# Pairwise products of a recommendation kernel: triple products as half as many matmuls of 154 columns, copies on 64 partitions, and GpSimd left with gathers only

## The chip, the cores and the metric

The kernel runs on one core of a Trainium2 chip. The metric is the device time of one execution in microseconds (us). Each core has TensorE (matrix products, written to PSUM), VectorE and ScalarE (elementwise work; both read PSUM), GpSimd (slower elementwise work, and it issues the gathers) and SyncE (plain transfers), each with its own instruction queue, tied together by semaphores.

## The reference

For 512 samples, 32 embedding rows of 64 numbers are gathered and two "CIN" layers are applied, then a small perceptron. Everything is float32.

```python
e = stack([tbl_f[ids[:, f]] for f in range(32)], axis=1)      # (512, 32, 64)
def cin(X, prev, W, b):                                       # X is e in both layers
    x = einsum('bmd,bhd->bmhd', X, prev).reshape(B, m * h, d)
    return einsum('oc,bcd->bod', W, x) + b[None, :, None]     # (512, 128, 64)
x1 = cin(e, e, W0, b0); x2 = cin(e, x1, W1, b1)
h = concatenate([x1.sum(2), x2.sum(2), dense_ctx], axis=1)    # (512, 272)
h = relu(h @ W_top1 + b_top1); h = relu(h @ W_top2 + b_top2)
y = h @ W_top3
```

## The kernel before

Only sums over the 64 dimensions leave the two layers, so the kernel never forms x1. It computes, for each sample, the triple products T[m; pair] = sum over d of e[m,d] e[h,d] e[h',d] for all unordered pairs (h, h'), and multiplies them by a coefficient matrix that it builds once from W0 and W1.

**Units.** The 512 samples are 16 units of 32 samples, numbered here 0 to 15; four units are a chunk. A unit is brought in by 8 gathers on GpSimd (128 rows of 64 numbers each), transposed by TensorE (`transpose_rows`), copied by ScalarE to `xx` (`act_xx`) and, as the pair sums of the first layer, to `prod` (`act_gram`, called "gram" below). VectorE forms the pairwise products in `prod` (`products`, three instructions for each half unit). One sample's pair columns are in two halves (e = 0, 1) of 77 columns each.

**Triple products.** `t_group` multiplies 64-row by 32-column tiles of `xx` with `prod`. A unit has four groups v = 0 to 3, of 32 matmuls in the program; in the trace each is two records (two passes), so a group is 64 records and the kernel has 4096. Groups with even and odd v use different PSUM banks, so group v+2 waits for the copies of group v. `copy_t` moves each group from PSUM to `t_sb`, one instruction on 128 partitions with 616 elements: ScalarE those of even v, VectorE those of odd v.

**Coefficients.** During units 0 to 2 TensorE also multiplies the weights (`weight_products`); the results are folded by additions on t_sb (`fold_first`, `fold_second`; shifts 0 to 5 on VectorE, 6 and 7 on GpSimd in the middle of its gathers, at gather 50 of 128), then transposed and copied to `coef` (`transpose_coef`, `copy_coef`). The copies to `coef` overwrite what the fold reads, so they wait for the whole fold. GpSimd also forms two thirds of the products of the second half of unit 3.

**Order of the later units.** From unit 4 on, `step` puts on TensorE: the four groups of unit u, the transposes of unit u+2, a quarter of `cin` for the chunk before (19 or so products of 128 columns, 38 records). The transposes of unit u+2 use one PSUM bank, and so wait for the gram copies of unit u+1, which ScalarE does in the same step. After unit 15 follow a whole `cin` and the perceptron. All orders are written out by hand in the queue of each engine.

Of the kernel before, what the change touches and what calls it, by code (L numbers as in the profile page):

```python
# [24 lines left out]
M = 32  # L25
# [23 lines left out]
def build(nc, table, ids, base, w1t, w0p, w0x, w0g, cin_b, top1, top1d, top2, top3, b_top, dense, out):  # L49
# [3 lines left out]
    with ExitStack() as ctx:  # L53
# [77 lines left out]
        pool_step = sem("pool_step")  # L131
        pool_prod = sem("pool_prod")
# [16 lines left out]
        DVE_SHIFTS, POOL_SHIFTS = range(0, 6), range(6, 8)  # L149
        FOLD_AT = 6 * TILES + 2  # L150
# [33 lines left out]

        def transpose_rows(pe, q, s):
# [11 lines left out]
        def t_group(pe, q, s, v):  # L197
# [6 lines left out]
            wait(pe, t_copied[v % 2], 2 * u + v // 2)  # L204
            for n in range(GROUP // 2):
                j = (v % 2) * GROUP // 2 + n
                for k in range(2):
                    for e in range(2):
                        for r in range(2):
                            x = (SUB // 2 * g + j) * 2 * M + HALF  # L210
                            y = (4 * j + 2 * k + e) * COLS
                            last = pe.matmul(bank(TG + 2 * (v % 2) + r, n * COLS, COLS, 32 * (2 * e + k), M),  # L212
                                             xx[s % 2][D * r:D * (r + 1), x:x + M],
                                             prod[2 * (s % 2) + g][D * r:D * (r + 1), y:y + COLS],
                                             start=True, stop=True)
            last.then_inc(t_done, 1)

        def copy_t(eng, copy, q, t_at, s, v):

            u = UNITS * q + s  # L220
            if s == 0 and v < 2:
                wait(eng, t_free, q)
            eng.wait_ge(t_done, 4 * u + v + 1)
            src = at(psum, (TG + 2 * (v % 2)) * BANK, [[1, COLS], [BANK, 2], [COLS, GROUP // 2]])
            dst = at(t_sb, t_at + s * UNIT + v * GROUP // 2, [[CHUNK, COLS], [SUB, 2], [1, GROUP // 2]])
            copy(dst, src).then_inc(t_copied[v % 2], 1)  # L226

        def act_copy_t(act, q, t_at, s, v):
            copy_t(act, lambda o, i: act.activation(o, i, ACT.Copy), q, t_at, s, v)  # L229

        def dve_copy_t(dve, q, t_at, s, v):
            copy_t(dve, dve.tensor_copy, q, t_at, s, v)
# [19 lines left out]
        def products(dve, q, s, g, part=None, first=0):  # L252
# [3 lines left out]
            if part in (None, first):  # L256
# [76 lines left out]
        def transpose_coef(pe, n):  # L333
            if n == 0:
                pe.wait_ge(fold_step, 2)
            if n == HALF // 4:
                pe.wait_ge(fold_step, 3)
                pe.wait_ge(pool_step, 2)
# [8 lines left out]
        def copy_coef(eng, copy, n):  # L347
            if n == COPIER.index(COPIER[n]):
                eng.wait_ge(fold_step, 3)
                eng.wait_ge(pool_step, 2)  # L350
# [11 lines left out]
        def cin(pe, c, t_at, part):  # L362

            if part == 0:
                for p in range(2):
                    pe.wait_ge(t_copied[p], (c + 1) * UNITS * 2)
# [22 lines left out]
        def _(pool):  # L389
# [7 lines left out]
            for u in range(CHUNKS * UNITS):  # L397
# [3 lines left out]
                for n in range(TILES):  # L401
                    c = (s * TILES + n) * D
                    g = u * TILES + n
                    if g == FOLD_AT:

                        products(pool, 0, 3, 1, 0)
                        products(pool, 0, 3, 1, 1).then_inc(pool_prod, 1)
                        pool.wait_ge(u_pairs, M)
                        pool.wait_ge(u_cross, M)
                        fold_first(pool, POOL_SHIFTS, pool_step)  # L410
                        pool.wait_ge(pool_step, 1)
                        fold_second(pool, POOL_SHIFTS, pool_step)
# [5 lines left out]
        def _(pe):  # L418
# [23 lines left out]
            for v in range(4):  # L442
                if v == 2:
                    pe.wait_ge(pool_prod, 1)
# [3 lines left out]
            for n in range(V_GROUPS):  # L448
                if n == C_BANKS.index(TG):
                    pe.wait_ge(t_copied[0], UNITS * 2)  # L450
# [21 lines left out]
            pe.wait_ge(t_copied[0], CHUNKS * UNITS * 2)  # L472
# [31 lines left out]
        def _(act):  # L504
# [21 lines left out]
            for s, (x0, x1, x2, x3) in enumerate(W_PARTS):  # L526
# [4 lines left out]
                piece(pieces, 1)  # L531
                for x in range(x0, x3):
                    if x == x1:
                        act_copy_t(act, 0, 0, s, 2)
# [190 lines left out]
```

## Time and profile before

| what | value |
|---|---|
| median of 3 runs | 259.52 us (259.13 to 260.51) |
| profiled execution, its own time | 256.67 us |
| its span, first to last instruction | 254.9 us |
| TensorE matmul busy | 207.9 us (82%) |
| GpSimd busy | 150.7 us (59%), of it 140.8 us in 128 gathers |
| VectorE, ScalarE busy | 127.2 us (50%), 84.5 us (33%) |

The span is what the trace shows; the execution's own time is 1.77 us longer. Busy shares are means over stages that have different limits, so the trace is read by stretches: until about 91 us the coefficients are made, until about 219 us the units run, and the rest is the last `cin` and the perceptron.

### The profile page before, as it was taken

To read this page: it belongs to the slowest core of one execution; us is meant where nothing else is said; L and a number is where in the kernel's file an instruction comes from. 1 tells how busy PE (TensorE), PEld (TensorE's weight loads), DVE (VectorE), ACT (ScalarE), POOL (GpSimd) and SP (SyncE) were. 2 spreads that over 40 slices of the span, in tenths; PEclk is the share of its full clock that TensorE was granted. 3 is DMA by queue.
4 is the path that set the end of the run, shared out by engine and by line. 5 is a ranking of instruction groups with operands and counts; after the bars stand their busy time and mean duration, and the time that the engine had idled before them with its cause. 6 is when DMAs were issued, how large, how long until landed. Compare 5 with 4: busy or idle time off the path is not lost.

```text
span 254.9 us, 10809 instructions
## 1 busy us (share of the span) xinstructions
PE 207.9 (82%) x5049; PEld 172.1 (68%) x5049; DVE 127.2 (50%) x194; ACT 84.5 (33%) x159; POOL 150.7 (59%) x142
## 2 busy tenths in 40 slices
PE   6997699499207989799795988949698797999995
PEld 6664567377207868688584977939597696899541
DVE  1559487636940767738649084682548552000000
ACT  2575457255202871423332143132324121100141
POOL 4778788877899778778778777877871000000000
PEclk9999999859955999999998899997999999999999
DMA  6810111111810111111111111111110000000000
GB/s 196 312 26 21 33 27 20 23 30 28 286 32 3 23 24 28 27 28 26 28 26 23 28 31 27 25 32 24 28 25 15 3 5 5 0 3 0 0 0 0
DMA packets 6564, 9.66 MB, mean 38 GB/s; under 512 B 2804, under 2 KB 3256, under 8 KB 6520
## 3 DMA queue, kind: packets, MB, share of 16 engines
q0 software_dynamic: 4096, 4.20, 8.6%
q1 hardware_dynamic: 2136, 4.19, 4.7%
q8 instruction: 39, 0.64, 1.0%
q10 hardware_dynamic: 288, 0.59, 0.7%
q14 instruction: 5, 0.04, 0.1%
HBM read 8.97 MB, written 0.00 MB: 35 GB/s over the span
## 4 chain that ended last, share of the span: by engine, by line
POOL 46%; PE 32%; issue 14%; DMA 4%; ACT 1%; DVE 1%; DVEq 0%; ACTq 0%; POOLq 0%
POOL rows L413 43%; PE psum L371 16%; PE psum L212 6%; DMA rows<-table,idx 3%; PE psum L491 3%; PE psum L482 3%; POOL t_sb L306 2%; POOL prod L261 2%; PE psum L280 2%; PE psum L193 1%; PE psum L286 1%; DMA t_sb<-ids 1%; ACT t_sb L229 1%; PE psum L474 0%; DVE t_sb L226 0%
## 5 line engine op out<-in xcount | busy, mean ns | idle before, releaser
L413 POOL DMA_INDIRECT rows<-table,idx x128 | 140.8, 1100 | 40.6 <-issue 38.3
L212 PE MATMUL psum<-prod,xx 64*32 64x77 f32 x4096 | 63.2, 240 | 22.8 <-POOL prod L261 12.2
L261 DVE TENSOR_TENSOR prod<-xx 128x1024 f32<-128x1024 f32 x62 | 73.7, 1218 | 7.4 <-ACT xx L241 4.6
L212 PEld LDWEIGHTS psum<-prod,xx 64*32 64x32 f32 x4096 | 50.6, 108 | 35.6 <-issue 16.8
L371 PE MATMUL psum<-t_sb,coef 128*128 128x128 f32 x552 | 65.5, 279 | 1.6 <-issue 1.6
L371 PEld LDWEIGHTS psum<-t_sb,coef 128*128 128x128 f32 x552 | 64.2, 195 | 1.9 <-issue 1.7
L226 DVE COPY t_sb<-psum 128x616 f32<-128x616 f32 x30 | 23.9, 797 | 50.0 <-PE psum L212 49.8
L229 ACT ACTIVATE t_sb<-psum 128x616 f32<-128x616 f32 x34 | 23.3, 684 | 75.7 <-PE psum L212 75.7
L292 ACT ACTIVATE t_sb<-psum 128x276 f32<-128x276 f32 x32 | 20.7, 648 | 19.1 <-PE psum L280 19.1
L241 ACT ACTIVATE xx<-psum 128x512 f32<-128x512 f32 x32 | 17.5, 595 | 26.7 <-PE psum L193 26.7
L280 PE MATMUL psum<-w0p_sb,w_sb 128*128 128x276 f32 x64 | 21.9, 424 | 2.6 <-issue 1.4
L193 PE MATMUL psum<-ident,rows 128*128 128x128 f32 x64 | 11.6, 310 | 14.2 <-DMA rows<-table,idx 11.5
L286 PE MATMUL psum<-w0x_sb,w_sb 128*128 128x256 f32 x64 | 20.8, 407 | 0.7 <-ACT t_sb L292 0.4
L660 DVE COPY prod<-psum 1x128 f32<-1x128 f32 x2 | 0.6, 293 | 39.0 <-PE psum L499 39.0
L296 DVE COPY coef<-psum 128x256 f32<-128x256 f32 x32 | 13.5, 421 | 12.1 <-PE psum L286 12.0
L193 PEld LDWEIGHTS psum<-ident,rows 128*128 128x128 f32 x64 | 7.8, 154 | 17.0 <-DMA rows<-table,idx 13.2
L286 PEld LDWEIGHTS psum<-w0x_sb,w_sb 128*128 128x128 f32 x64 | 11.0, 193 | 6.8 <-ACT t_sb L292 4.7
L280 PEld LDWEIGHTS psum<-w0p_sb,w_sb 128*128 128x128 f32 x64 | 11.4, 195 | 5.7 <-issue 1.5
L379 ACT ACTIVATE w_sb<-psum,cin_bias 128x128 f32<-128x128 f32 x8 | 2.9, 368 | 31.3 <-PE psum L371 31.3
L250 ACT ACTIVATE prod<-psum 128x256 f32<-128x256 f32 x32 | 13.1, 408 | 0.0
L343 PE MATMUL psum<-ident,t_sb 128*128 128x128 f32 x69 | 10.2, 308 | 0.5 <-ACT coef L548 0.4
L343 PEld LDWEIGHTS psum<-ident,t_sb 128*128 128x128 f32 x69 | 9.0, 160 | 1.5 <-ACT coef L548 0.7
(33 smaller groups left out, 94.1 us busy)
## 6 DMA issues: line engine op xcount, KB each, us to landing
rows<-table,idx POOLq DMA_INDIRECT x128
w_sb<-w1t SPq DMA_DIRECT2D x3, 512.0 KB, 7.6
w_sb<-top SPq DMA_DIRECT2D x2, 512.0 KB, 5.4
t_sb<-w0x ACTq DMA_DIRECT2D x1, 512.0 KB, 4.6
w0x_sb<-w0g SPq DMA_DIRECT2D x1, 512.0 KB, 3.9
w_sb<-w1t SPq DMA_DIRECT2D x1, 384.0 KB, 5.7
t_sb<-w0p SPq DMA_DIRECT2D x1, 276.0 KB, 4.7
w_sb<-w1t SPq DMA_DIRECT2D x1, 128.0 KB, 4.9
```

The lines of the kernel that those rows point to most:

```text
L193: last = pe.matmul(bank(XT, 128 * t, 128), rows[:, c:c + 2 * D], ident[:, :], is_transpose=True, start=True, stop=True)
L212: last = pe.matmul(bank(TG + 2 * (v % 2) + r, n * COLS, COLS, 32 * (2 * e + k), M), xx[s % 2][D * r:D * (r + 1), x:x + M], prod[2 * (s % 2 ...
L226: copy(dst, src).then_inc(t_copied[v % 2], 1)
L229: copy_t(act, lambda o, i: act.activation(o, i, ACT.Copy), q, t_at, s, v)
L241: act.activation(dst, src, ACT.Copy).then_inc(xx_ready, 1)
L261: last = dve.tensor_tensor(at(p, e * COLS, [[2 * COLS, SUB], [HALF, SHIFTS], [1, HALF]]), at(x, x0, [[M, SUB], [0, SHIFTS], [1, HALF]]), a ...
L280: pe.matmul(bank(W_BANKS[2 * x % 3], 0, 4 * VCOLS), w, w0p_sb[:, :], start=True, stop=True)\
L286: pe.matmul(bank(W_BANKS[(2 * x + 1) % 3], 0, HALF * HALF), w, w0x_sb[:, c:c + HALF * HALF], start=True, stop=True).then_inc(u_done, 1)
L292: act.activation(at(t_sb, coef_t_at + x, [[M, 4], [128, VCOLS]]), src, ACT.Copy).then_inc(u_pairs, 1)
L343: last = pe.matmul(bank(C_BANKS[n % 4], (i - 4 * n) * 128, 128), t_sb[:, c:c + 128], ident[:, :], is_transpose=True, start=True, stop=True)
L371: last = pe.matmul(bank(n, 0, CHUNK), w[:, wc:wc + O], t_sb[:, t_at + tc:t_at + tc + CHUNK], start=first, stop=end)
L413: pool.indirect_dma_start(rows[:, c:c + D], None, table[:, :], bass.IndirectOffsetOnAxis(ap=idx[:, g:g + 1], axis=0))\
```

## The change

The two column halves of a sample go into one matmul of 154 columns, so a group has 16 matmuls (32 records) instead of 32. To fill the same PSUM partitions, the column tiles now hold two samples (p = 0, 1) where they held two halves; the ids are put in another order for it. The halves then lie beside each other on the same partitions, while `t_sb` wants them on different ones, so a group is copied by four instructions of 64 partitions and 308 elements, two for each p. ScalarE does both p of even v and p = 0 of odd v, VectorE p = 1 of odd v; in unit 3 ScalarE does all. All fold additions and all products go to VectorE, and GpSimd only gathers.

```diff
         def t_group(pe, q, s, v):
...
-            wait(pe, t_copied[v % 2], 2 * u + v // 2)
-            for n in range(GROUP // 2):
-                j = (v % 2) * GROUP // 2 + n
-                for k in range(2):
-                    for e in range(2):
+            for n in range(2):
+                wait(pe, t_copied[n], copied(n, 4 * u + v - 1))
+            for n in range(2):
+                for p in range(2):
+                    j = 4 * (v % 2) + 2 * p + n
+                    x, y = (SUB // 2 * g + j) * 2 * M + HALF, 4 * j * COLS
+                    for k in range(2):
                         for r in range(2):
...
-                            last = pe.matmul(bank(TG + 2 * (v % 2) + r, n * COLS, COLS, 32 * (2 * e + k), M),
+                            last = pe.matmul(bank(TG + 2 * (v % 2) + r, 2 * n * COLS, 2 * COLS, 32 * (2 * p + k), M),
...
-        def copy_t(eng, copy, q, t_at, s, v):
+        def copy_t(eng, copy, n, q, t_at, s, v):
...
-            src = at(psum, (TG + 2 * (v % 2)) * BANK, [[1, COLS], [BANK, 2], [COLS, GROUP // 2]])
-            dst = at(t_sb, t_at + s * UNIT + v * GROUP // 2, [[CHUNK, COLS], [SUB, 2], [1, GROUP // 2]])
-            copy(dst, src).then_inc(t_copied[v % 2], 1)
+            for p in range(2):
+                if copier(4 * u + v, p) != n:
+                    continue
...
+                for e in range(2):
+                    src = at(psum, (TG + 2 * (v % 2)) * BANK + e * COLS, [[1, COLS], [BANK, 2], [2 * COLS, 2]], D * p, D)
+                    dst = at(t_sb, t_at + s * UNIT + v * GROUP + 4 * p, [[CHUNK, COLS], [2, 2], [1, 2]], D * e, D)
+                    last = copy(dst, src)
+                last.then_inc(t_copied[n], 1)
...
+        def copier(group, p):
+            return int(p == 1 and group % 2 == 1 and group // 4 != UNITS - 1)
...
-                    if g == FOLD_AT:
-
-                        products(pool, 0, 3, 1, 0)
-                        products(pool, 0, 3, 1, 1).then_inc(pool_prod, 1)
...
-                        fold_second(pool, POOL_SHIFTS, pool_step)
...
-            fold_first(dve, DVE_SHIFTS, fold_step)
+            fold_first(dve, range(2 * SHIFTS), fold_step)
             dve.wait_ge(fold_step, 1)
-            fold_second(dve, (0, SHIFTS), fold_step)
-            fold_second(dve, [s for s in DVE_SHIFTS if s % SHIFTS], fold_step)
+            for i in range(SHIFTS):
+                fold_second(dve, (i, SHIFTS + i), fold_step)
```

**ScalarE in one unit from unit 5 on.** Before, between the `xx` copies (line 241) of two units, it has two group copies (229) and two gram copies (250):

```order
L241 ACTIVATE xx<-psum 128x512 [waits t_done,xt_done] x2
L229 ACTIVATE t_sb<-psum 128x77x2x4 [waits t_done]
L250 ACTIVATE prod<-psum 128x32x8 [waits t_done,xt_done]
L229 ACTIVATE t_sb<-psum 128x77x2x4 [waits t_done]
L250 ACTIVATE prod<-psum 128x32x8 [waits t_done,xt_done]
L241 ACTIVATE xx<-psum 128x512 [waits t_done,xt_done] x2
```

Of the change, the same place (line 237 is the group copy, line 258 the gram copy):

```order
L237 ACTIVATE t_sb<-psum 64x77x4 [waits t_done]
L237 ACTIVATE t_sb<-psum 64x77x4
L237 ACTIVATE t_sb<-psum 64x77x4 [waits t_done]
L237 ACTIVATE t_sb<-psum 64x77x4
L237 ACTIVATE t_sb<-psum 64x77x4 [waits t_done]
L237 ACTIVATE t_sb<-psum 64x77x4
L258 ACTIVATE prod<-psum 128x32x8 [waits t_done,xt_done]
L237 ACTIVATE t_sb<-psum 64x77x4 [waits t_done]
L237 ACTIVATE t_sb<-psum 64x77x4
L237 ACTIVATE t_sb<-psum 64x77x4 [waits t_done]
L237 ACTIVATE t_sb<-psum 64x77x4
L237 ACTIVATE t_sb<-psum 64x77x4 [waits t_done]
```

Six copies stand ahead of the first gram copy and six more ahead of the second, which comes right after the last row; before it was one and one.

**GpSimd at gather 50.** Before (line 413 is the gather, 261 products, 306 fold additions):

```order
L413 DMA rows<-table,idx 128x64 [waits xt_done]
L413 DMA rows<-table,idx 128x64
L261 TENSOR_TENSOR prod<-xx 128x16x64 [waits t_done,xx_ready]
L261 TENSOR_TENSOR prod<-xx 128x16x64
L306 TENSOR_TENSOR t_sb<-t_sb,coef 128x32x16 [waits u_cross,u_pairs]
L306 TENSOR_TENSOR t_sb<-t_sb,coef 128x32x16
L306 TENSOR_TENSOR t_sb<-t_sb,coef 128x2x10x16 [waits pool_step]
L306 TENSOR_TENSOR t_sb<-t_sb,coef 128x2x6x16
L306 TENSOR_TENSOR t_sb<-t_sb,coef 128x2x9x16
L306 TENSOR_TENSOR t_sb<-t_sb,coef 128x2x7x16
L413 DMA rows<-table,idx 128x64 x6
L413 DMA rows<-table,idx 128x64 [waits xt_done]
```

Of the change, its gathers (line 408) run through:

```order
L408 DMA rows<-table,idx 128x64 [waits xt_done]
L408 DMA rows<-table,idx 128x64 x7
L408 DMA rows<-table,idx 128x64 [waits xt_done]
L408 DMA rows<-table,idx 128x64 x7
L408 DMA rows<-table,idx 128x64 [waits xt_done]
L408 DMA rows<-table,idx 128x64 x7
```

The products and the six additions are gone from between the gathers, with their waits for the weights.

**VectorE ahead of and in the fold.** Before, from the last group copy of unit 2 (line 226; 296 is a weight copy, 306 the fold, 265 the last part of the products):

```order
L226 COPY t_sb<-psum 128x77x2x4 [waits t_done]
L296 COPY coef<-psum 128x256 [waits u_done]
L265 TENSOR_TENSOR prod<-xx 128x32x4 [waits t_done,xx_ready]
L296 COPY coef<-psum 128x256 [waits u_done]
L306 TENSOR_TENSOR t_sb<-t_sb,coef 128x64x16 [waits u_cross,u_pairs]
L306 TENSOR_TENSOR t_sb<-t_sb,coef 128x64x16
L306 TENSOR_TENSOR t_sb<-t_sb,coef 128x32x16 x2
L306 TENSOR_TENSOR t_sb<-t_sb,coef 128x2x4x16 x2
L306 TENSOR_TENSOR t_sb<-t_sb,coef 128x2x12x16 [waits fold_step]
L306 TENSOR_TENSOR t_sb<-t_sb,coef 128x2x4x16 x3
L306 TENSOR_TENSOR t_sb<-t_sb,coef 128x2x15x16
L306 TENSOR_TENSOR t_sb<-t_sb,coef 128x32
```

Of the change, from one products instruction ahead of that copy (lines 269 and 273 products, 233 group copy, 304 weight copy, 314 fold):

```order
L269 TENSOR_TENSOR prod<-xx 128x16x64 [waits t_done,xx_ready]
L233 COPY t_sb<-psum 64x77x4 [waits t_done]
L233 COPY t_sb<-psum 64x77x4
L304 COPY coef<-psum 128x256 [waits u_done]
L269 TENSOR_TENSOR prod<-xx 128x16x64
L304 COPY coef<-psum 128x256 [waits u_done]
L273 TENSOR_TENSOR prod<-xx 128x32x4
L314 TENSOR_TENSOR t_sb<-t_sb,coef 128x64x16 [waits u_cross,u_pairs]
L314 TENSOR_TENSOR t_sb<-t_sb,coef 128x64x16 x3
L314 TENSOR_TENSOR t_sb<-t_sb,coef 128x2x4x16 x2
L314 TENSOR_TENSOR t_sb<-t_sb,coef 128x2x12x16 [waits fold_step]
L314 TENSOR_TENSOR t_sb<-t_sb,coef 128x2x4x16 x3
```

Two products instructions of 16x64 elements have come in ahead of the fold, and the first additions of shifts 4 to 7 are one instruction of 64x16 for each k.

## Rows read from the trace of the kernel before

**Rows 1.** The page: shares of the chain that ended last, by engine.
```profile
POOL 46%; PE 32%; issue 14%; DMA 4%; ACT 1%; DVE 1%; DVEq 0%; ACTq 0%; POOLq 0%
```

**Rows 2.** The timeline of GpSimd: start, length, work, then idle time before.
```profile
73.72 4.00 POOL L261 TENSOR_TENSOR prod<-xx 128x1024 f32<-128x1024 f32 x2
...
77.66 5.37 POOL L306 TENSOR_TENSOR t_sb<-t_sb,coef 128x512 f32<-128x512 f32 x6
...
83.19 0.98 POOL L413 DMA_INDIRECT rows<-table,idx  x1 [0.16 <-issue]
...
189.99 0.95 POOL L413 DMA_INDIRECT rows<-table,idx  x1 [0.30 <-issue]
```

**Rows 3.** The timeline of TensorE around the fold and at the first unit after.
```profile
77.77 2.34 PE L212 MATMUL psum<-prod,xx 64*32 64x77 f32 x128 [12.19 <-POOL prod L261]
...
80.04 3.63 PE L343 MATMUL psum<-ident,t_sb 128*128 128x128 f32 x16
...
84.74 4.82 PE L343 MATMUL psum<-ident,t_sb 128*128 128x128 f32 x40 [0.25 <-ACT coef L548]
...
91.12 3.17 PE L212 MATMUL psum<-prod,xx 64*32 64x77 f32 x192
```

**Rows 4.** The timeline of TensorE: transposes, a quarter of second-layer products, the end.
```profile
160.01 0.66 PE L193 MATMUL psum<-ident,rows 128*128 128x128 f32 x4
...
160.51 4.41 PE L371 MATMUL psum<-t_sb,coef 128*128 128x128 f32 x38
...
164.84 2.51 PE L212 MATMUL psum<-prod,xx 64*32 64x77 f32 x174
...
199.51 1.57 PE L212 MATMUL psum<-prod,xx 64*32 64x77 f32 x128
...
218.68 1.14 PE L474 MATMUL psum<-w_sb 16*128 16x512 f32 x8
```

**Rows 5.** The timeline of all engines: one unit's first two groups handed over.
```profile
200.44 0.68 ACT L229 ACTIVATE t_sb<-psum 128x616 f32<-128x616 f32 x1 [3.99 <-PE psum L212]
...
201.03 0.40 ACT L250 ACTIVATE prod<-psum 128x256 f32<-128x256 f32 x1
...
201.27 0.69 PE L212 MATMUL psum<-prod,xx 64*32 64x77 f32 x40 [0.20 <-ACT t_sb L229]
```

**Rows 6.** The timeline of ScalarE: a 256-element activation and the next.
```profile
84.56 0.43 ACT L250 ACTIVATE prod<-psum 128x256 f32<-128x256 f32 x1
...
84.84 0.62 ACT L548 ACTIVATE coef<-psum 128x512 f32<-128x512 f32 x1
```

**Rows 7.** The groups of instructions by line and shape: busy us, mean ns.
```profile
L229 ACT ACTIVATE t_sb<-psum 128x616 f32<-128x616 f32 x34 | 23.3, 684 | 75.7 <-PE psum L212 75.7
```

**Rows 8.** The timeline of VectorE: the fold, and the copies after it.
```profile
63.80 7.95 DVE L306 TENSOR_TENSOR t_sb<-t_sb,coef 128x1024 f32<-128x1024 f32 x18
...
83.12 0.69 DVE L356 COPY coef<-psum 128x512 f32<-128x512 f32 x1 [10.24 <-POOL t_sb L306]
```

**Rows 9.** The groups by line and shape: what one fold addition costs VectorE.
```profile
L306 DVE TENSOR_TENSOR t_sb<-t_sb,coef 128x1024 f32<-128x1024 f32 x2 | 2.4, 1222 | 0.1
...
L306 DVE TENSOR_TENSOR t_sb<-t_sb,coef 128x512 f32<-128x512 f32 x2 | 1.3, 685 | 0.0
```

**Rows 10.** The chain in order of time: a gather's landing.
```profile
168.46 3.66 DMA rows<-table,idx
```

**Rows 11.** The timeline of TensorE: three waits before transposes, and one unit's next start.
```profile
138.77 1.11 PE L193 MATMUL psum<-ident,rows 128*128 128x128 f32 x4 [1.91 <-DMA rows<-table,idx]
...
144.89 3.15 PE L212 MATMUL psum<-prod,xx 64*32 64x77 f32 x192
...
172.16 1.08 PE L193 MATMUL psum<-ident,rows 128*128 128x128 f32 x4 [2.28 <-DMA rows<-table,idx]
...
184.67 0.66 PE L193 MATMUL psum<-ident,rows 128*128 128x128 f32 x4 [1.74 <-issue]
```

**Rows 12.** Stretches: length, busy time by engine (count), granted clock, DMA.
```profile
172.10:178.80 6.70, 6.64 (x44) 6.57 (x44) 1.32 (x2) 1.34 (x3) 5.18 (x6) 0.75 0.12 25
```

More of the change, by code:

```diff
@@ L181, in _, with copied @@
             sp.wait_ge(stored, 16)
+        def copier(group, p):
+            return int(p == 1 and group % 2 == 1 and group // 4 != UNITS - 1)
+        def copied(n, groups):
+            return sum(copier(i, p) == n for i in range(groups) for p in range(2))
         def transpose_rows(pe, q, s):
@@ L228, in act_copy_t @@
         def act_copy_t(act, q, t_at, s, v):
-            copy_t(act, lambda o, i: act.activation(o, i, ACT.Copy), q, t_at, s, v)
+            copy_t(act, lambda o, i: act.activation(o, i, ACT.Copy), 0, q, t_at, s, v)
         def dve_copy_t(dve, q, t_at, s, v):
-            copy_t(dve, dve.tensor_copy, q, t_at, s, v)
+            copy_t(dve, dve.tensor_copy, 1, q, t_at, s, v)
         def act_xx(act, q, s, g):
@@ L250, in act_gram, with products @@
             act.activation(dst, src, ACT.Copy).then_inc(gram_ready, 1)
-        def products(dve, q, s, g, part=None, first=0):
+        def products(dve, q, s, g, part=None):
             u = UNITS * q + s
             p, x, x0 = prod[2 * (s % 2) + g], xx[s % 2], g * SUB // 2 * 2 * M
-            if part in (None, first):
+            if part in (None, 0):
                 dve.wait_ge(xx_ready, 2 * u + g + 1)
@@ L333, in transpose_coef @@
         def transpose_coef(pe, n):
[L334 to L338, printed above, removed]
+            if n < HALF and n % 4 == 0:
+                pe.wait_ge(fold_step, 2 + n // 4)
             if n >= 4:
@@ L364, in cin @@
             if part == 0:
-                for p in range(2):
-                    pe.wait_ge(t_copied[p], (c + 1) * UNITS * 2)
+                for n in range(2):
+                    pe.wait_ge(t_copied[n], copied(n, (c + 1) * UNITS * 4))
                 wait(pe, acc_free, 2 * c)
@@ L449, in _ @@
                 if n == C_BANKS.index(TG):
-                    pe.wait_ge(t_copied[0], UNITS * 2)
+                    for p in range(2):
+                        pe.wait_ge(t_copied[p], copied(p, UNITS * 4 - 1))
                 transpose_coef(pe, n)
@@ L471, in _ @@
             pe.wait_ge(gram_ready, 2 * CHUNKS * UNITS)
-            pe.wait_ge(t_copied[0], CHUNKS * UNITS * 2)
+            for n in range(2):
+                pe.wait_ge(t_copied[n], copied(n, CHUNKS * UNITS * 4 - 1))
             for j in range(TOP1 // 128):
```

49 lines of the change are left out of this document (16 added, 33 removed).

## The prediction

> **What bounds the kernel now.** I read the chain that ended last first, then the timeline engine by engine, since the shares are a mean over stages. The chain is GpSimd for 46% and TensorE for 32% [rows 1]: gathers first, TensorE last. On GpSimd the gathers follow each other with only the issue gap between them, except from 73.72 to 83.19 us, where two products instructions and six fold additions stand in their way [rows 2]. The same 9.5 us hold up TensorE: it waits 12.19 us for the products of unit 3 [rows 3], and VectorE waits 10.24 us for the GpSimd additions before it may copy a coefficient [rows 8]. From unit 4 on, which starts at 91.12 us [rows 3], two streams run abreast. The gathers from number 50 to number 127 take 189.99 - 83.19 = 106.8 us for 77 steps, 1.387 us each or 11.1 us for a unit [rows 2]. TensorE waits for some of them before its transposes, and for none at others [rows 11]. After 218.68 us there is only the last `cin` and the perceptron, 254.9 - 218.68 = 36.2 us [rows 4], which the change leaves as it is.
>
> **The early stage.** What goes: the 9.5 us on GpSimd. What comes on VectorE: two products instructions, of the 1024-element shape, 1.22 us each [rows 9], 2.4 us; VectorE waits in short pieces in that stage, and I let half of it hide, so the fold starts 1.2 us later than 63.80, at 65.0 [rows 8]. The fold was 18 additions in 7.95 us [rows 8]. Two of 512 elements become 1024, 2 x (1.222 - 0.685) = 1.1 us; four more have 320 + 288 + 224 + 192 = 1024 elements together, at (1.222 - 0.685) / 512 = 1.05 ns an element 1.1 us, and some 0.07 us each for starting, 0.3 us [rows 9]. So 10.4 us: it ends at 75.4. The coefficient copies then start at 75.5 instead of 83.12 [rows 8], 7.6 us earlier. Part is given back: before, the first transposes of coefficients ran at 3.63 us for 16 records (227 ns) and later ones at 4.82 for 40 (120 ns) [rows 3], that is, the clock was down after the long wait and up again only when copying began. TensorE will idle here again, now shorter, and some 12 records of the copying phase will run low: 12 x 0.107 = 1.3, taken as 1.2 us. Unit 4 starts at 91.1 - 7.6 + 1.2 = 84.7 us. If all of the 2.4 us shows, it is 85.9; if the clock costs nothing, 83.5. ScalarE has 16 copies of unit 3 to do in that time, 16 x 0.33 = 5.3 us, hidden behind the 10.4 us of the fold.
>
> **The gathers.** Number 50 now starts at 73.72, so the last starts at 73.72 + 106.8 = 180.5; I add 0.5 us for the work moved to VectorE, which runs beside gathers. From start to landing a gather takes 3.66 us [rows 10]. Unit 15 is there at 184.7.
>
> **A unit from 4 to 13.** The groups: before, 128 records took 1.57 us, 12.3 ns each [rows 4]. Records of 128 columns on the full array go every (164.84 - 160.51) / 38 = 114 ns [rows 4], 0.89 ns a column; 154 columns over the eight tiles are then 17 ns, and 32 of them 0.55 us, against 0.79 for 64 records now. So the old rate was not set by columns, and a group gets 0.24 us shorter; the other end is no gain at all.
>
> The copies: a 616-element copy takes 0.684 us [rows 7], and the next activation starts 201.03 - 200.44 = 0.59 us after it [rows 5]. A 256-element one is followed after 84.84 - 84.56 = 0.28 us [rows 6]. On the line between them 308 elements are 0.28 + 52 x (0.31 / 360) = 0.325 us. No row shows 64 partitions, or partitions 64 to 127 written to 0 to 63. The cost lies between 0.28 (the smaller shape) and 0.59 (if halving brings nothing); I take 0.325, since both rows are PSUM reads and differ in length alone.
>
> What sets the unit: the transposes of unit u+2 wait for both gram copies of unit u+1, and the second now stands behind twelve group copies on ScalarE. From the start of the unit: first group and its hand-over 0.75 (0.55 and the 0.14 by which ScalarE started after 0.79 us of records: 200.44 - 199.51 = 0.93 [rows 4, 5]), twelve copies 3.9, two gram copies 0.56, the end of the last 0.12, hand-over to TensorE 0.15 (201.12 to 201.27 [rows 5]): 5.5 us. Then transposes 0.5 and the `cin` quarter 4.33 [rows 4]: 10.3 us. VectorE's two copies and its products fit beside this. The third group starts at about 2.3 us, the fourth at 2.95, and TensorE has nothing from 3.5 to 5.5.
>
> That idle time costs more than itself. Transposes after 1.91 and 2.28 us of waiting took 1.11 and 1.08 us; after 1.74 us, 0.66 [rows 11]. After the 2.28 us the granted clock was 0.75 over the next 6.7 us [rows 12], a mix of the full level (2.4 GHz) and half of it (1.2 GHz), for 44 records that at full clock need 4.83 + 0.23: 1.6 us lost. The other case took 144.89 - 138.77 = 6.12 us [rows 11] against 4.83: 1.3 lost. With 2.0 us idle in every unit, and 1.1 us before the third group, I take seven falls in ten units at 1.45 us: 1.0 us a unit. Sum 11.3 us.
>
> A rule of the Trainium skill bears on this ("TensorEngine Tiling (Array Packing)", section PSUM Bottleneck): tiling speeds up TensorE but not the emptying of PSUM, which may become the limit, and copies should be vectorised. The copies' row puts a size on it: ScalarE's share of a unit's copies goes from 2 x 0.59 = 1.2 us to 3.9. By the rule the gain of the groups, 4 x 0.24 us, would be lost and the unit be as long as its copies make it; the sum above says the same by the queue.
>
> **Sum.** Unit 14 starts at 84.7 + 10 x 11.3 = 197.7. Units 14 and 15 have no transposes: fourth group done at 3.55, `cin` 4.33, 7.9 us each, to 213.5. With 36.2 us: span 249.7 against 254.9. The profiled execution took 256.67, 1.77 more than its span, and the median is 2.85 above that: 249.7 + 4.6 = 254.3, say 254.4 us. Unit 15's transposes are then at 84.7 + 9 x 11.3 + 5.5 = 191.9, 7 us after its gathers, so the gathers no longer count.
>
> **Rivals.**
> - *Gathers still bind.* If the clock does not fall, a unit takes 10.3 us, and unit 15's transposes could go at 182.9, before 184.7. Then 184.7 + 4.8 + 15.8 + 36.2 = 241.5, or 246.1 us; 247.6 with one fall. For it: 1.74 us of waiting passed without a fall, and the new wait is barely longer. Against: both longer ones fell.
> - *A fall in every unit*, at 1.6 us: 11.9 us a unit, unit 14 at 203.7, span 255.7, 260.3 us. All that the fold gave is given back, no change. For it: the idle time is the same in each unit.
> - *Dearer copies*, the slower case. ScalarE's twelve copies are on the path in ten units and six in each of the last two, 132 in all. 5.1 us lie between 254.4 and 259.5, so a copy of 0.365 us, 0.04 more than I take, makes it even. At 0.42 it is 254.4 + 12.5 = 267; at 0.59 it would be 289. For it: nothing in the trace shows such a copy, and the margin is small. Against: two rows of other lengths lie on one line.
> - *The groups do not speed up*: three of them are on the path, with at most 0.2 us each in a unit's chain; within the forecast's own range.
>
> **Chances and range.** Forecast (250 to 258, the clock falling in some units) 0.40; gathers bind or few falls (under 250) 0.19; a fall nearly everywhere, or copies at about 0.365 (258 to 261) 0.16; copies dearer still 0.25. A difference of 0.5% (1.3 us) is about what a measurement tells from none. So faster 0.59, same 0.16, slower 0.25. The range runs from the first rival, 246, to the copy of 0.42 us, 267; the forecast's own is 250 to 258.
>
> **What would show it.** Right: GpSimd's last gather starts near 181; the first coefficient copy near 75.5 and unit 4 near 84.7; a 308-element copy followed by the next after 0.325 us; TensorE idle some 2 us before the transposes, released by the gram copy and not by a DMA; units of 11.3 us with the clock low in most. Wrong: copies that start over 0.36 us apart; transposes that wait for gathers again (rival one); a fold that ends after 77 us; groups still at 0.79 us.

## The result and the profile after

The changed kernel takes 278.07 us (median of 10 runs, 276.01 to 279.92); the kernel before, over 10 runs of its own, 258.61 us. The ratio is 1.082, 95% interval 1.076 to 1.088: 8% slower, where 254.4 us had been forecast and 267 was the end of the range. The profiled execution has a span of 277.0 us.

The page of the changed kernel: busy time, granted clock in 40 slices, the chain that ended last, and three groups (busy us, mean ns, idle time before them).

```profile
PE 210.4 (76%) x3001; PEld 171.8 (62%) x3001; DVE 138.3 (50%) x230; ACT 143.9 (52%) x321; POOL 145.5 (53%) x134
...
PEclk9799999979669595979597979597979599999999
...
PE 52%; ACT 25%; issue 9%; POOL 6%; DVE 5%; DMA 2%; DVEq 0%; ACTq 0%
...
L237 ACT ACTIVATE t_sb<-psum 64x308 f32<-64x308 f32 x196 | 82.4, 420 | 57.3 <-PE psum L214 54.7
...
L233 DVE COPY t_sb<-psum 64x308 f32<-64x308 f32 x60 | 28.8, 480 | 72.5 <-PE psum L214 72.0
...
L214 PE MATMUL psum<-prod,xx 64*32 64x154 f32 x2048 | 44.4, 295 | 22.6 <-ACT t_sb L237 19.4
```

Against [rows 1] the chain has moved from GpSimd (46%, now 6%) to TensorE with ScalarE: ScalarE was 1% of it and is 25%. One copy of 64 partitions and 308 elements lasts 420 ns on ScalarE; what the forecast priced was the distance from one copy to the next, 0.325 us, which is read below. The granted clock, at 9 in nearly all slices before, is at 5 to 7 in every second or third one.

The early stage went nearly as forecast. The timeline of VectorE (start, length, work), with the fold and VectorE's first coefficient copy:

```profile
65.52 10.29 DVE L314 TENSOR_TENSOR t_sb<-t_sb,coef 128x1024 f32<-128x1024 f32 x22
...
76.87 0.68 DVE L360 COPY coef<-psum 128x512 f32<-128x512 f32 x1
```

The fold starts at 65.5 and takes 10.3 us, and VectorE's copies begin at 76.9 (75.5 forecast) against 83.12 [rows 8]. The timeline of TensorE at the first coefficient transposes, unit 4, unit 14 and the end of the units:

```profile
71.93 3.65 PE L348 MATMUL psum<-ident,t_sb 128*128 128x128 f32 x16 [2.49 <-DVE t_sb L314]
...
85.27 1.37 PE L214 MATMUL psum<-prod,xx 64*32 64x154 f32 x64
...
223.32 1.29 PE L214 MATMUL psum<-prod,xx 64*32 64x154 f32 x64
...
240.85 1.14 PE L469 MATMUL psum<-w_sb 16*128 16x512 f32 x8
```

Unit 4 starts at 85.27 (84.7 forecast; 91.12 in [rows 3]). Then ten units take 223.32 - 85.27 = 138.05 us, 13.8 each, where 11.3 was forecast and the kernel before needed 10.8, from 91.12 to 199.51 [rows 3, 4]. The gathers (number 50 and the last) are not what they wait for:

```profile
75.33 1.00 POOL L408 DMA_INDIRECT rows<-table,idx  x1 [0.30 <-issue]
...
185.88 1.24 POOL L408 DMA_INDIRECT rows<-table,idx  x1 [0.30 <-issue]
```

One unit, from its start at 114.03 to the transposes, in the timeline of all engines:

```profile
114.03 1.29 PE L214 MATMUL psum<-prod,xx 64*32 64x154 f32 x64
...
114.90 2.61 ACT L237 ACTIVATE t_sb<-psum 64x308 f32<-64x308 f32 x6 [5.63 <-PE psum L214]
...
116.89 1.44 PE L214 MATMUL psum<-prod,xx 64*32 64x154 f32 x64 [1.56 <-ACT t_sb L237]
...
117.53 0.41 ACT L258 ACTIVATE prod<-psum 128x256 f32<-128x256 f32 x1
...
117.83 2.59 ACT L237 ACTIVATE t_sb<-psum 64x308 f32<-64x308 f32 x6
...
120.45 0.40 ACT L258 ACTIVATE prod<-psum 128x256 f32<-128x256 f32 x1
...
120.99 0.63 PE L195 MATMUL psum<-ident,rows 128*128 128x128 f32 x4 [2.67 <-ACT prod L258]
```

Six group copies take 2.61 us, five steps of 0.44 and one of 0.42: they do not overlap at all. The second gram copy ends at 120.85, the transposes start 0.14 us later, 6.96 us after the start of the unit, and TensorE has waited 2.67 us. What follows in the timeline of TensorE, and then two such stretches with their granted clock (the seventh figure, ahead of the DMA share):

```profile
121.46 6.04 PE L375 MATMUL psum<-t_sb,coef 128*128 128x128 f32 x38
...
127.42 1.29 PE L214 MATMUL psum<-prod,xx 64*32 64x154 f32 x64
...
135.31 4.91 PE L375 MATMUL psum<-t_sb,coef 128*128 128x128 f32 x27
```

```profile
107.00:114.00 7.00, 6.95 (x42) 6.89 (x42) 1.53 (x3) 1.08 (x2) 5.59 (x5) 0.67 0.13 27
...
134.40:141.60 7.20, 7.17 (x45) 7.08 (x45) 1.56 (x3) 1.34 (x3) 5.75 (x5) 0.69 0.12 23
```

The `cin` quarter of 38 records takes 6.04 us where it was 4.41 in [rows 4]. The row at 135.31 shows the first 27 records of the next unit's quarter; whole, it has 40 and takes 6.36 us. The clock fell in every unit, to a mean of 0.67 or 0.69 of full over these two stretches. The list of waits puts sizes on the two stalls (us in all, how many, the longest):

```profile
PE psum L195 <- ACT prod L258: 26.9, 10, 2.8
...
PE psum L214 <- ACT t_sb L237: 19.4, 14, 1.9
```

### The profile page after: what moved, and what is told of

Read it like the earlier page. It is cut to its first block, busy times and chain, and to the rows that moved or that the text cites. A ratio compares the mean times of both kernels' runs of the same rounds, so it can differ in the third digit from the quotient of the medians.

```text
span 277.0 us, 6980 instructions
## 1 busy us (share of the span) xinstructions
PE 210.4 (76%) x3001; PEld 171.8 (62%) x3001; DVE 138.3 (50%) x230; ACT 143.9 (52%) x321; POOL 145.5 (53%) x134
## 4 chain that ended last, share of the span: by engine, by line
PE 52%; ACT 25%; issue 9%; POOL 6%; DVE 5%; DMA 2%; DVEq 0%; ACTq 0%
PE psum L375 31%; ACT t_sb L237 19%; POOL rows L408 6%; PE psum L214 5%; PE psum L195 4%; DVE t_sb L314 4%; ACT prod L258 3%; PE psum L348 3%; PE psum L486 2%; PE psum L477 2%; PE psum L294 2%; ACT t_sb L300 2%; DMA rows<-table,idx 1%; PE psum L288 1%; ACT xx L249 1%
## 5 line engine op out<-in xcount | busy, mean ns | idle before, releaser
L408 POOL DMA_INDIRECT rows<-table,idx x128 | 144.8, 1131 | 40.9 <-issue 38.7
L237 ACT ACTIVATE t_sb<-psum 64x308 f32<-64x308 f32 x196 | 82.4, 420 | 57.3 <-PE psum L214 54.7
L269 DVE TENSOR_TENSOR prod<-xx 128x1024 f32<-128x1024 f32 x64 | 76.4, 1221 | 2.7 <-ACT xx L249 2.0
L375 PE MATMUL psum<-t_sb,coef 128*128 128x128 f32 x552 | 76.4, 308 | 0.0
L375 PEld LDWEIGHTS psum<-t_sb,coef 128*128 128x128 f32 x552 | 75.9, 225 | 0.5 <-issue 0.5
L233 DVE COPY t_sb<-psum 64x308 f32<-64x308 f32 x60 | 28.8, 480 | 72.5 <-PE psum L214 72.0
L214 PE MATMUL psum<-prod,xx 64*32 64x154 f32 x2048 | 44.4, 295 | 22.6 <-ACT t_sb L237 19.4
L214 PEld LDWEIGHTS psum<-prod,xx 64*32 64x32 f32 x2048 | 30.7, 105 | 34.0 <-issue 28.5
L249 ACT ACTIVATE xx<-psum 128x512 f32<-128x512 f32 x32 | 17.5, 596 | 13.4 <-PE psum L195 13.4
L294 PEld LDWEIGHTS psum<-w0x_sb,w_sb 128*128 128x128 f32 x64 | 11.7, 206 | 14.6 <-ACT t_sb L300 12.2
L348 PE MATMUL psum<-ident,t_sb 128*128 128x128 f32 x69 | 11.9, 351 | 3.5 <-DVE t_sb L314 2.5
L348 PEld LDWEIGHTS psum<-ident,t_sb 128*128 128x128 f32 x69 | 11.0, 187 | 4.4 <-issue 2.8
## 6 DMA issues: line engine op xcount, KB each, us to landing
t_sb<-w0p SPq DMA_DIRECT2D x1, 276.0 KB, 5.6
```

Of the source, the lines that this page charges most:

```text
L214: last = pe.matmul(bank(TG + 2 * (v % 2) + r, 2 * n * COLS, 2 * COLS, 32 * (2 * p + k), M), xx[s % 2][D * r:D * (r + 1), x:x + M], prod[2 ...
L233: last = copy(dst, src)
L237: copy_t(act, lambda o, i: act.activation(o, i, ACT.Copy), 0, q, t_at, s, v)
L269: last = dve.tensor_tensor(at(p, e * COLS, [[2 * COLS, SUB], [HALF, SHIFTS], [1, HALF]]), at(x, x0, [[M, SUB], [0, SHIFTS], [1, HALF]]), a ...
L294: pe.matmul(bank(W_BANKS[(2 * x + 1) % 3], 0, HALF * HALF), w, w0x_sb[:, c:c + HALF * HALF], start=True, stop=True).then_inc(u_done, 1)
L348: last = pe.matmul(bank(C_BANKS[n % 4], (i - 4 * n) * 128, 128), t_sb[:, c:c + 128], ident[:, :], is_transpose=True, start=True, stop=True)
```

## The experiments

A span comes from one profiled execution of a kernel, a time is a median, and each ratio is to the kernel before, run again beside it. Below, a span is often split in three, by the starts of unit 4, of unit 14 and of the perceptron's first matmul in the timeline of TensorE (us):

| kernel | unit 4 starts | ten units, 4 to 13 | units 14 and 15 |
|---|---|---|---|
| before | 91.12 | 108.4 | 19.2 |
| change | 85.27 | 138.1 | 17.5 |
| gram copies first | 82.81 | 112.4 | 17.5 |
| fillers | 84.68 | 119.2 | 17.5 |
| early stage alone | 83.61 | 111.4 | 20.1 |
| wide matmuls, old copies | 82.11 | 112.6 | 15.0 |
| more copies on VectorE | 82.52 | 112.1 | 17.3 |
| same partitions | 81.69 | 137.1 | 16.8 |

Six kernels run the same code up to unit 4 (the change, gram copies first, fillers, more on VectorE, and the two combinations at the end, at 83.56 and 84.82), and still start it between 82.5 and 85.3. The difference is the clock: from 76.5 to 85.2 us the change was granted 0.75, the gram-first kernel 1.00 from 75.4 to 82.8. So up to 2.8 us of a difference between two spans can come from ahead of unit 4 alone.

### Gram copies first

```diff
                 for g in range(2):
-                    act_copy_t(act, q, t_at, s, 2 * g)
-                    act_copy_t(act, q, t_at, s, 2 * g + 1)
                     if ahead[1]:
                         act_gram(act, *ahead[1], g)
+                for v in range(4):
+                    act_copy_t(act, q, t_at, s, v)
```

> The changed kernel with one edit: in each later unit ScalarE does both gram copies ahead of the twelve group copies. Theory Q (the queue on ScalarE ahead of the gram copies delays the transposes, 2.7 us of idle TensorE in each unit, and the clock falls behind it): the transposes follow the fourth group at once, the clock stays at its full level in most units, a unit takes about 9.2 us by TensorE and is then set by the gathers, 11.1 us; the last gather lands near 190.5 us, and the span is 190.5 + 4.8 + 17 + 36 = 249 us, some 251 us of time, about 10% under the changed kernel. Rival T (TensorE or the copies themselves are too slow, whatever the order): twelve copies of 0.44 us and the two gram copies still fill 6 us a unit, and a unit stays above 12.5 us; 270 us or more.

Measured: 250.78 us, ratio to before 0.975 (0.968 to 0.983), span 249.0, as theory Q had it to the microsecond. The timeline of TensorE, one unit that waits for a gather and one that doesn't:

```profile
104.81 1.43 PE L214 MATMUL psum<-prod,xx 64*32 64x154 f32 x64 [1.53 <-ACT t_sb L237]
...
108.92 1.11 PE L195 MATMUL psum<-ident,rows 128*128 128x128 f32 x4 [2.67 <-DMA rows<-table,idx]
...
109.83 5.58 PE L375 MATMUL psum<-t_sb,coef 128*128 128x128 f32 x38
...
118.18 1.44 PE L214 MATMUL psum<-prod,xx 64*32 64x154 f32 x64 [1.56 <-ACT t_sb L237]
...
119.55 0.66 PE L195 MATMUL psum<-ident,rows 128*128 128x128 f32 x4
```

At 119.55 the transposes follow the fourth group at once; at 108.92 they wait for a DMA, the gather. From unit 5 on a unit without such a wait takes 9.0 to 9.3 us, one with it 13.4 to 14.6, and the ten units average 11.2, the gathers' pace. The last gather starts at

```profile
187.48 0.94 POOL L408 DMA_INDIRECT rows<-table,idx  x1 [0.30 <-issue]
```

and the transposes of unit 15 start at 190.41; the last that wait for a gather are those of unit 14, at 179.03. Nothing was done to the number or the size of the copies, so their sum on ScalarE (12 x 0.435 us a unit) is no bound; the 27 us of time are the place of the gram copies behind them, with what hangs on it. Of the 28.0 us of span, 25.6 lie in the ten units and 2.5 ahead of unit 4, where the two kernels do not differ.

### Fillers: the same queue, TensorE not idle

```diff
                 if ahead[2]:
+                    for n in range(10):
+                        pe.matmul(bank(SPARE, 0, 128), ident[:, :], ident[:, :], start=True, stop=True)
                     transpose_rows(pe, *ahead[2])
```

> The changed kernel with ten matmuls of 128 columns (identity by identity, into a bank nobody reads) between the fourth group and the transposes of each later unit, which fill some 2.3 of the 2.7 us that TensorE waits there; they compute nothing that is used. Theory Q with the clock: the transposes start at the same distance from the unit's start (7.0 us), but the clock does not fall, so the transposes and the cin quarter take 4.8 instead of 6.4 us, 1.6 us a unit over ten units: 16 us less, about 262 us. Rival: the slow cin quarters come from something else than the idle time (the copies beside them, for one): they stay at 6.4 us, and the time stays at 278 us or grows by what the fillers overrun.

Measured: 260.13 us, ratio to before 1.007 (1.003 to 1.012), span 257.5 against 277.0 in the change. The timeline of TensorE (line 458 is the fillers):

```profile
108.82 1.31 PE L214 MATMUL psum<-prod,xx 64*32 64x154 f32 x64
...
113.03 2.50 PE L458 MATMUL psum<-ident 128*128 128x128 f32 x20
...
115.78 0.63 PE L195 MATMUL psum<-ident,rows 128*128 128x128 f32 x4 [0.25 <-ACT prod L258]
...
116.24 4.41 PE L375 MATMUL psum<-t_sb,coef 128*128 128x128 f32 x38
...
120.58 1.29 PE L214 MATMUL psum<-prod,xx 64*32 64x154 f32 x64
```

The transposes start 6.96 us after the unit's start, as in the change, so the queue is untouched. But the `cin` quarter takes 4.41 us, and the unit 11.76. Work that computes nothing took away 19.5 us of span, 18.9 of it in the ten units (138.05 to 119.17): that is what the falling clock cost there, 1.9 us in each.

### The early stage alone, and with wide matmuls

```diff
                 for n in range(TILES):
                     c = (s * TILES + n) * D
                     g = u * TILES + n
-                    if g == FOLD_AT:
-
-                        products(pool, 0, 3, 1, 0)
...
```

The folds and products go to VectorE as in the change; matmuls and copies stay as before.

> The kernel before with only the early part of the change: all fold additions and products on VectorE, GpSimd only gathers; the matmuls of 77 columns and the copies of 616 elements stay. By the steps of the prediction for the early stage, unit 4 starts 6.5 us earlier than before (84.7 instead of 91.1) and the gathers are 6 to 9 us ahead. A unit then takes some 10 us by TensorE and 11 by the gathers: the span falls by 5 to 9 us, to 246 to 250 (about 250 us of time, ratio 0.965 to 0.98). Rival: the gain of the early stage is lost because the gathers, slowed by more two-input work on VectorE, set the end: less than 3 us gained.

The second kernel has the loops of `t_group` of the change too, and still the old `copy_t`, one copy of 616 elements a group.

> As the kernel before it in this list (gathers only on GpSimd), with the matmuls of 154 columns as well, but the old copies, one for a group on 128 partitions with 616 elements: the halves of the columns are then left on the wrong partitions, so what the later products read is not the right layout; all else is as in the change. Theory: the wide matmuls alone are a small gain, a group 0.65 us instead of 0.8, and with one copy of 0.59 us on each engine nothing waits long: a unit at the pace of the gathers, span 0 to 4 us below the gathers-only kernel. Rival: the wide matmuls themselves cost (accesses to PSUM, or a longer hand-over to the copies): slower than the gathers-only kernel by more than 2 us.

Measured: the first 252.59 us, ratio 0.973 (0.964 to 0.982), span 251.3; the second 247.73 us, ratio 0.962 (0.955 to 0.969), span 245.8. The timeline of TensorE in the first (unit 4, end of the units) and its group of triple products:

```profile
83.61 3.19 PE L210 MATMUL psum<-prod,xx 64*32 64x77 f32 x192
...
215.16 1.14 PE L457 MATMUL psum<-w_sb 16*128 16x512 f32 x8
```

```profile
L210 PE MATMUL psum<-prod,xx 64*32 64x77 f32 x4096 | 63.6, 239 | 14.5 <-issue 12.4 <-ACT t_sb L227 1.1 <-DVE t_sb L224 0.7
```

The same of the second:

```profile
82.11 1.36 PE L209 MATMUL psum<-prod,xx 64*32 64x154 f32 x64
...
209.63 1.14 PE L457 MATMUL psum<-w_sb 16*128 16x512 f32 x8
```

```profile
L209 PE MATMUL psum<-prod,xx 64*32 64x154 f32 x2048 | 45.9, 308 | 5.1 <-ACT t_sb L227 5.0
```

Unit 4 starts at 83.6 and 82.1: the early stage is worth 7.5 us there, but the gathers, which start their last at 186.88 in the first, take half of it back: 3.6 us of span, where 5 to 9 were expected. With the wide matmuls the span is 5.5 us less again (0 to 4 expected), and each of the second kernel's four times is below each of the first's, though the intervals of the two ratios overlap. None of the 5.5 lies in the ten units, where the gathers bind both (111.4 and 112.6 us): 1.5 are the start of unit 4, and 5.2 are units 14 and 15, which have no gathers to wait for (20.1 and 15.0 us). The matmuls waited 12.4 us for issue in 77-column form, and none in the other. So two of the three parts of the change gain, and the copies are what turned it, through the queue that they stand in.

### More copies on VectorE

```diff
-            return int(p == 1 and group % 2 == 1 and group // 4 != UNITS - 1)
+            return int(p == 1 and (group % 2 == 1 or group >= 4 * UNITS) and group // 4 != UNITS - 1)
...
                 for g in range(2):
+                    dve_copy_t(dve, q, t_at, s, 2 * g)
                     dve_copy_t(dve, q, t_at, s, 2 * g + 1)
```

> The changed kernel with p = 1 of the even groups copied by VectorE as well from unit 4 on: eight group copies instead of twelve ahead of the second gram copy on ScalarE, eight instead of four on VectorE; the order stays. Theory Q: the second gram copy ends 4 x 0.435 = 1.7 us earlier, the idle time before the transposes shrinks from 2.7 to about 1.2 us and the clock falls less often: a unit takes 10.5 to 12 instead of 13.6 us, 258 to 264 us in all. Rival: VectorE, with copies of 0.49 us and its products, becomes the late one, and a unit stays above 13 us.

Measured: 250.13 us, ratio 0.977 (0.964 to 0.990), span 248.1; better than theory Q had it. The timeline of TensorE:

```profile
117.43 1.29 PE L214 MATMUL psum<-prod,xx 64*32 64x154 f32 x64
...
119.41 0.76 PE L214 MATMUL psum<-prod,xx 64*32 64x154 f32 x32 [0.70 <-DVE t_sb L233]
...
120.42 0.76 PE L214 MATMUL psum<-prod,xx 64*32 64x154 f32 x32 [0.25 <-DVE t_sb L233]
...
122.69 0.63 PE L195 MATMUL psum<-ident,rows 128*128 128x128 f32 x4 [1.51 <-ACT prod L258]
```

The third group starts 1.98 us after the unit's start instead of 2.86, the transposes 5.26 instead of 6.96, and the wait before them is 1.51 us: the clock stays up, and this unit takes 10.29 us. It did not stay up everywhere. In unit 5 the same wait was followed by slow work:

```profile
100.96 1.09 PE L195 MATMUL psum<-ident,rows 128*128 128x128 f32 x4 [1.51 <-ACT prod L258]
...
101.84 5.49 PE L375 MATMUL psum<-t_sb,coef 128*128 128x128 f32 x38
```

Four of the ten units show such a fall: after 1.81 and 1.51 us of waiting for the gram copy, and after 2.58 and 2.64 us for a gather; after six other waits of 1.51 to 1.57 us there was none. The ten units take 112.1 us, 11.2 each, inside the 10.5 to 12 expected. The 258 to 264 us beside it did not follow from that: ten units at 10.5 to 12 instead of 13.6 make 247 to 262 us. The sum was off, not the mechanism.

### How close copies follow each other

Three kernels on the 0.435 us. First, copies that write the partitions they read:

```diff
-                    dst = at(t_sb, t_at + s * UNIT + v * GROUP + 4 * p, [[CHUNK, COLS], [2, 2], [1, 2]], D * e, D)
+                    dst = at(t_sb, t_at + s * UNIT + v * GROUP + 4 * e, [[CHUNK, COLS], [2, 2], [1, 2]], D * p, D)
```

> The changed kernel with copies that write the partitions they read (64 p to 64 p), so that two copies in a row have the same partitions; the halves of the columns land on the wrong partitions, which changes what the later products read. Number, size and queue of the copies are as in the change. In the change the copies follow each other after 0.435 us and last 0.42. Theory S (a copy that starts on other partitions than the one before does not overlap it): within a pair the second follows after about 0.32 us, between pairs still after 0.43, so a unit is some 0.6 us shorter, 6 to 9 us in all. Rival H (half the partitions, or this shape, never overlaps): 0.43 everywhere, and 278 us.

Measured: 273.23 us, ratio 1.070 (1.055 to 1.084), span 271.8. The timeline of ScalarE, six copies and then overlapping pieces of them (start, length from the first to the last end):

```profile
110.44 2.25 ACT L237 ACTIVATE t_sb<-psum 64x308 f32<-64x308 f32 x6 [6.27 <-PE psum L214]
...
110.44 0.42 ACT L237 ACTIVATE t_sb<-psum 64x308 f32<-64x308 f32 x1 [6.27 <-PE psum L214]
...
110.44 0.73 ACT L237 ACTIVATE t_sb<-psum 64x308 f32<-64x308 f32 x2 [6.27 <-PE psum L214]
...
110.77 0.85 ACT L237 ACTIVATE t_sb<-psum 64x308 f32<-64x308 f32 x2
```

The starts are 110.44, 110.77, 111.20, 111.52, 111.96: steps of 0.32 to 0.33 within a pair on equal partitions, of 0.43 and 0.44 between pairs. Theory S. But the gain of 5.2 us of span (6 to 9 expected) is hardly theirs: 3.6 of it lie ahead of unit 4, and the ten units together gained 0.9. The timeline of TensorE in this kernel shows where the rest went:

```profile
115.77 1.09 PE L195 MATMUL psum<-ident,rows 128*128 128x128 f32 x4 [2.13 <-ACT prod L258]
...
116.65 6.63 PE L375 MATMUL psum<-t_sb,coef 128*128 128x128 f32 x38
```

The transposes start 6.30 us after their unit (109.47) instead of 6.96, and wait 2.13 instead of 2.67 us; then the `cin` quarter takes 6.63 instead of 6.04. The clock fell in all ten units here too, after waits of 2.13 to 2.28 us, and each fall cost more than in the change: the granted level after it was 0.62 to 0.65.

Second, small copies on all partitions, four for a group on ScalarE, none on VectorE:

```diff
-                    src = at(psum, (TG + 2 * (v % 2)) * BANK + e * COLS, [[1, COLS], [BANK, 2], [2 * COLS, 2]], D * p, D)
-                    dst = at(t_sb, t_at + s * UNIT + v * GROUP + 4 * p, [[CHUNK, COLS], [2, 2], [1, 2]], D * e, D)
+                    src = at(psum, (TG + 2 * (v % 2) + e) * BANK + p * COLS, [[1, COLS], [2 * COLS, 2]])
+                    dst = at(t_sb, t_at + s * UNIT + v * GROUP + 4 * p + 2 * e, [[CHUNK, COLS], [1, 2]])
```

> The changed kernel with every group copied by four ScalarE instructions of 128 partitions and 154 elements (VectorE copies none), which leaves the column halves on the wrong partitions. It shows how close small copies on all partitions follow each other. Theory S: they last about 0.3 us and follow after about 0.2 us, an overlap of 0.1 as between longer copies. Rival H' (copies this short do not overlap, whatever the partitions): they follow no sooner than they last.

One execution, 249.17 us, span 247.3. A run of eight copies in the timeline of ScalarE, and their group:

```profile
105.63 1.65 ACT L237 ACTIVATE t_sb<-psum 128x154 f32<-128x154 f32 x8 [5.02 <-PE psum L214]
```

```profile
L237 ACT ACTIVATE t_sb<-psum 128x154 f32<-128x154 f32 x256 | 54.0, 335 | 53.4 <-PE psum L214 53.1
```

Eight in 1.65 us with a mean of 0.335: a step of (1.65 - 0.335) / 7 = 0.19, an overlap of 0.15 us. So shortness does not prevent it. Sixteen copies a unit are here ahead of the second gram copy, four more than in the change, and this one execution has a span 29.7 us shorter. The copies are half as long as the change's and VectorE has none, so it is not the same work; but 16 x 0.19 = 3.0 us of ScalarE against 12 x 0.435 = 5.2 says that the number of instructions is not what costs, their spacing is.

Third, the order of the change's four copies, by destination:

```diff
-            for p in range(2):
-                if copier(4 * u + v, p) != n:
-                    continue
+            mine = [p for p in range(2) if copier(4 * u + v, p) == n]
+            if mine:
...
-                for e in range(2):
+            for e in range(2):
+                for p in mine:
...
```

> The changed kernel with the four ScalarE copies of an even group in another order: both that write partitions 0 to 63 first, then both that write 64 to 127. In the change each copy writes other partitions than the one before it, and none overlaps; with equal source and destination a pair overlapped by 0.1 us. If the destination decides (theory D), the second copy of each such pair follows after 0.32 us though its source changes, 0.45 us less in a unit's four pairs, and the time falls by 2 to 6 us under 278; if the source counts as well (theory B), 0.43 to 0.44 us stay everywhere and 278 us.

Measured: 278.63 us, ratio 1.083 (1.075 to 1.091), the change's own time. The six copies of a unit's first half in the timeline of ScalarE:

```profile
115.14 2.61 ACT L238 ACTIVATE t_sb<-psum 64x308 f32<-64x308 f32 x6 [5.58 <-PE psum L214]
```

2.61 us again. A pair with one destination and two sources does not overlap: theory B, the source counts as well. In the change itself every pair has one source and two destinations, which did not overlap either.

### Both repairs, and fillers with the first

The gram copies first with the copies shared out as above:

> Both repairs at once: the gram copies ahead of the group copies, and p = 1 of all groups on VectorE from unit 4 on. Each alone ends at 250 to 251 us, set by the gathers (last one started near 187.5 us). If the gathers alone set the end, both together give no more: 248 to 251 us. If the longer groups of units 14 and 15 (no gathers wait there) still count, they give 1 to 2 us each way less: 246 to 248.

Measured: 250.64 us, ratio 0.973 (0.963 to 0.984), span 248.1. No more than each alone: the gathers set the pace up to unit 14. And the gram copies first with six fillers:

> The changed kernel with the gram copies ahead of the group copies and six unused matmuls of 128 columns (1.4 us) between the fourth group and the transposes. With the gram copies first, TensorE waits 2.7 to 3.1 us for a gather in every second unit, and the clock falls behind it. If that fall is what keeps its units at the gathers' pace or over it, the fillers give 1 to 3 us (248 to 250 us of time); if the gathers alone set the pace, the time stays at 251; if the fillers only lengthen the units that do not wait (9.1 to 10.5 us), it also stays, since the gathers take 11.2.

Measured: 250.46 us, ratio 0.980 (0.972 to 0.988), against 0.975 for gram copies first alone; the intervals overlap, so the fillers gave nothing that can be told. Its span is 246.8 against 249.0, and its ten units take 108.3 us against 112.4, with unit 4 starting 2.0 us later; one profile of each does not settle what that is worth.

Four kernels with the reference's whole computation (early stage alone, gram copies first, more on VectorE, both) are thus 2.3 to 2.7% faster than before and some 10% faster than the change. Their intervals overlap; none is shown to be the best.

## Why the prediction was wrong, step by step

The forecast span was 249.7, the measured one 277.0, 27.3 us more. By the prediction's own steps: unit 4 +0.6; ten units 138.05 for 113.0, +25.0; units 14 and 15 240.85 - 223.32 = 17.5 for 15.8, +1.7; the tail 36.15 for 36.2.

- **The early stage** was right to 1.4 us in each term: fold 10.3 us (10.4), VectorE's first coefficient copy 76.9 (75.5), unit 4 at 85.27 (84.7). That the last is right to 0.6 is partly luck, since the same code started unit 4 anywhere from 82.5 to 85.3.
- **The mechanism of a unit** was right: the second gram copy behind twelve group copies, the transposes released by it and not by a gather. The gram-first kernel shows it by taking it away.
- **The copies' price failed**, the first of the two mis-sized terms: "0.28 + 52 x (0.31 / 360) = 0.325 us", said to hold because "both rows are PSUM reads and differ in length alone". They also had all 128 partitions, and so has what follows them. A copy lasts 0.420, less than the 0.44 or so on the line between the 0.40 and the 0.684 of the shorter and the longer one [rows 5, 7], but the next one starts after 0.435 instead of 0.1 before its end. Twelve of them are 1.3 us more a unit, the hand-over of the first group 0.87 for 0.75 another 0.1: 6.96 for 5.5. The rival "dearer copies" named this cost and had a quarter of the chance; at 0.435 its own formula gives 254.4 + 132 x 0.11 = 268.9.
- **The falls of the clock failed** in size, the second term: "seven falls in ten units at 1.45 us", 1.0 us a unit. It was 2.0 in each of ten: from the transposes to the next unit 13.8 - 7.0 = 6.8 us for 4.83 without a fall, and the filler kernel returned 18.9 us in the ten units.
- **The sum with both put right**, in spans: 249.7 + 132 x 0.11 + 10 x 1.0 = 274.2; with the hand-overs (12 x 0.1) and unit 4 (0.6) it is 276.0 of the 277.0 measured. In times the same sum gives 268.9 + 10 x 1.0 = 278.9 against 278.07, but that is luck: the forecast put the median 4.6 us above the profiled span, as it was before, and in the change it is 1.1 us above.
- **The rivals.** "A fall in every unit" was right as to the falls; "dearer copies" as to the copies. I priced each alone, against the forecast, and ended the range at the dearer of the two single cases. Both came true, and 278 lay outside. That the dearer copies brought the falls is not shown: in the kernel with equal partitions TensorE waited 2.13 to 2.28 us before the transposes, near the 2.0 forecast, and all ten units fell there too, each losing some 2.4 to 2.7 us (7.2 to 7.7 us from the transposes to the next unit, for 4.8 to 5.1 without a fall). Shorter waits of some 1.5 us, in the kernel with more on VectorE, mostly brought none. So "seven falls in ten units" was too few even for the wait that was forecast.
- **The gathers** were taken to start their last at 189.99 in the kernel before; that row is number 126, and number 127 starts 1.26 us later. So the pace before was (191.25 - 83.19) / 77 = 1.40 us a step, not 1.387, and in the change, from 75.33 to 185.88, it was 1.44. The last starts 5 us later than the 181 forecast; in the change that did not count, as forecast, but in the repaired kernels the gathers set the pace of the ten units.
- **The groups**: two take 1.29 us for 1.57 [rows 4], a gain as forecast. Alone the wide matmuls go with 5.5 us less of span; with the change's copies on top the span is 31.2 us more. The rule on PSUM named in the prediction ("TensorEngine Tiling (Array Packing)" in the Trainium skill, section PSUM Bottleneck) is not what these runs show: by it the emptying of PSUM may become the limit, and with the gram copies first the same copies empty the same PSUM at 11.2 us a unit instead of 13.8. The order in ScalarE's queue was the limit, not the rate of copying.

## What to carry to other kernels

Before adding instructions to a queue, look at what stands behind them there: here twelve copies were cheap in total and ruinous ahead of two short ones that another engine needed, and moving those two lines up gave back 27 us. Price the distance from one instruction to the next in the same pattern of partitions, not the instruction. And where TensorE waits in every unit, price the fall of the clock with the wait and not as a separate case; shortening the wait may give nothing back, as from 2.67 to 2.13 us here, while filling it with unused matmuls tells in one run what the fall costs.

## What the runs showed of the hardware

- Two ScalarE copies in a row from PSUM overlap by about 0.1 us when they have the same source and destination partitions (step 0.32, length 0.42), and not at all when either differs (0.435). Copies on all partitions overlapped by 0.15 us at 154 elements and by 0.09 at 616 (step 0.59, length 0.684, in the kernel before). VectorE's pairs in the change took 0.98 us for two of 0.48, the same picture.
- A repeated wait of 2.1 to 2.8 us ahead of the transposes brought a fall of the clock in all ten units of the change and of the kernel with equal partitions; ahead of it stood two groups of matmuls and a wait of 1.3 to 1.9 us. The granted level over the 6.4 to 7.7 us after it was 0.62 to 0.74, a mix of 2.4 and 1.2 GHz. The length of the wait alone does not decide it: in the kernel with more on VectorE a wait of 1.51 us brought a fall in one unit and none in the next two, and in the kernel with wide matmuls and old copies one of 2.30 us in unit 4 brought none (granted 1.00 over the next 4.8 us).
- With half as many records in the groups, the 12.4 us that matmuls waited for issue went away, and the packets of the queue that brings instructions went from 39 to 23 (early stage alone against wide matmuls with old copies). That these waits were for instructions to arrive is argued from this, and not shown.
